# Three GCN layers of a graph network: a blanked bank and one add per slot, scaling moved behind the sum

## The chip, the cores and the metric

The kernel runs on one core of a Trainium2 chip. The metric is device time in microseconds (us) of one execution, median of three; lower is better. Engines are called TensorE (PE, its weight loads PEld), VectorE (DVE), ScalarE (ACT), GpSimd (POOL) and SyncE (SP, which here only issues DMA transfers).

## The reference, cut to what matters

Four blocks work on 50,000 nodes of 128 features and 25,000 edges: three GraphSAGE layers, three GCN layers, an edge MLP and an attention layer. Each takes `relu(layernorm(x))` and adds its result to x. The change concerns the GCN block, and the tail of the SAGE block that feeds it:

```python
deg = segment_sum(ones, dst)           # with a self loop on every node
dinv = rsqrt(deg); norm = dinv[src] * dinv[dst]
def layer(x, W, b):
    h = x @ W
    return segment_sum(h[src] * norm[:, None], dst) + b
residual = x @ Wr + br
h = relu(layer(x, W0, b0)) + residual
h = relu(layer(h, W1, b1))
h = relu(layer(h, W2, b2))
```

## The kernel before, in words

Edges are sorted by target once. Nodes lie in 98 blocks (NB) of 512 rows; a block is a tile of 128 partitions x 4 rows x 128 features, 256 KB. Edges lie in 196 chunks of 128 (NC). A list made by `plan` pairs each chunk with the row groups that its targets touch: 588 pairs, handled four at a time, which gives 147 **slots**. Of each pair the product of a 128x128 one-hot matrix with a chunk of gathered rows gives the contribution of that chunk to one row group (128 rows). A table in SBUF (`tabs`) holds for each pair the place in the ring of chunks (read by TensorE), the place in the ring of sums (read by VectorE) and how many chunks must have landed.

`conv_layer` (line 1236) is one layer; sage0, sage1, sage2, gcn0, gcn1 and gcn2 are six calls of it. Its engines:

- GpSimd gathers chunk after chunk of table `T_in` from DRAM into `G`, a ring of 16 (line 1297).
- SyncE issues per step the one-hot tile of a slot (line 1317), the block of `S_in` that seeds the sums (the "own rows", `prefill`, line 1128), and the loads and stores of the blocks that are being finished. It takes them in program order; each waits on its semaphores, and those behind it wait too.
- TensorE, `work`: loads four registers (places in `G`) and one more (chunks needed), waits until the adds of the slot before last are done (two PSUM banks `psS`), and makes four products (line 1399, shown as 8 matmuls, since an fp32 product takes two), each with `start=True`, into its own quarter of the bank. In the opening, and in sage2 throughout, three products of a constant (line 1391, "fillers") are put ahead.
- VectorE, `add`: four instructions per slot, 128x128 each (line 1466), `AG = psS * WS + AG`, where `WS` is the scale of the target (1/deg or dinv) per pair, to a place read from four registers. Each waits for the one before it.

`AG` is a ring of 56 blocks (RB). A block is complete 49 to 51 slots after its rows were seeded; so a layer has an **opening** of 51 slots (OPEN) with nothing but slots, and then a **steady** stretch of 98 steps, each with one slot and the finishing of one block. `sweep` writes this out: every engine runs a list of (lag, count, function); at step s it calls function f for item s - lag, in the order of the list. TensorE's sweep is unrolled, those of the others are loops. An engine takes its instructions in order, so a wait in one function holds up all that stand behind it.

The finishing of block b, by layer:

- gcn0: `turn` transposes the sum (line 1412), ScalarE `evacuate` adds the bias and takes the relu (1568), TensorE `project` multiplies the kept input with Wr (1419), VectorE `add_res` adds it (1482), TensorE `multiply` by W1 (1431), ScalarE `take` makes `To = dinv * psO` (1616) and `So = dinv2 * psO` (1627), and SyncE stores T and S (1132). The staging tiles To and So are rings of two: `take` of block b+2 waits until the stores of block b have landed. SyncE stores at step b + OPEN + 7, behind that step's one-hot load (waits for the slot four back), own-row load and `load_g` (waits for the `add_res` three blocks later).
- gcn1: the same without the residual; VectorE `take_bias` makes So from To and the next layer's bias row (1535).
- gcn2: ScalarE takes the relu of the finished sum (1581, Z), VectorE adds it to x (1497), takes the statistics (1504, 1510, 1517, 1519) around ScalarE's square root (1588), and ScalarE applies the layer norm (1599). x and h are stored. There is no product behind the sum.
- sage2: leaky relu and join on VectorE, the same norm, then transpose, evacuate, product with W0 and the two copies To and So on ScalarE; four stores (x, GT, T, S).

## Time and profile before

| | |
|---|---|
| median of 3 runs | 8188.31 us (8181.11 to 8188.47) |
| profiled execution | 8168.03 us, span 8166.3 us |
| TensorE's granted clock, mean | 0.874 of full |
| busy | PE 6020.0 (74%), PEld 4238.6, DVE 5142.1 (63%), ACT 3086.1, POOL 3575.4 |
| sage2's steady stretch | about 2890 to 3512 us |
| gcn0 | first gather 3525.7 us, opening to about 3650, steady to 4097 |
| gcn1 | first gather 4100.5 us, opening to about 4230, steady to 4612 |
| gcn2 | opening to about 4741 us, steady to 5222 |

The stages were found from the first and last start of each tile's instructions. A window row gives for a stretch the busy time and the number of instructions of each engine, then the clock that TensorE was granted (1.00 is 2.4 GHz, 0.50 is 1.2 GHz), the mean busy share of the 16 DMA engines and what they moved. In the timeline a bracket tells how long the engine had been idle and whose event ended that. Divided by the instructions that one step makes on VectorE (4 in an opening, 5 in gcn0, 8 in gcn1, 15 in gcn2, 16 in sage2), the count of a window gives the steps in it.

### The profile page before, as it was taken

How to read it: one execution, taken by the hardware profiler on the slowest of the kernel's cores; microseconds unless marked ns; L12 is line 12 of the kernel's file. 1: busy time of each engine (PE TensorE's matmuls, PEld its weight loads, DVE VectorE, ACT ScalarE, POOL GpSimd, SP SyncE). 2: the span in 40 equal slices, each digit the busy share in tenths (PEclk: the TensorE clock that was granted, in tenths of full speed). 3: DMA queues.
4: the chain of work that ended last, by engine and by line, in shares of the span. 5: the costliest groups of instructions: out<-in, count | busy, mean ns of one | idle time of the engine just before them, and what ended most of it. 6: DMA issues, size and time to landing. Idle time of an engine off the chain costs nothing. (4 is left out here: it accounts for less than half of the span.)

```text
span 8166.3 us, 156189 instructions
## 1 busy us (share of the span) xinstructions
PE 6020.0 (74%) x31021; PEld 4238.6 (52%) x31118; DVE 5142.1 (63%) x17972; ACT 3086.1 (38%) x7991; POOL 3575.4 (44%) x3847
## 2 busy tenths in 40 slices
PE   6769977687979766667766744599999962334998
PEld 1334423566857645545656543488887632223554
DVE  7968779787757666644456667444444335555998
ACT  1522215442513157725614334323232420002887
POOL 1633316354343322142243332245454027776999
PEclk9989969899999988889999965699999975555999
DMA  5033310488788788778777787566665972222554
GB/s 207 1 130 122 119 74 1 167 295 265 264 269 280 240 290 287 256 246 292 247 254 249 249 284 250 189 193 188 192 188 170 328 263 59 60 59 81 164 166 136
DMA packets 885583, 1587.16 MB, mean 194 GB/s; under 512 B 128087, under 2 KB 234482, under 8 KB 884104
## 3 DMA queue, kind: packets, MB, share of 16 engines
q1 hardware_dynamic: 608358, 1158.24, 42.0%
q0 software_dynamic: 109888, 241.89, 11.2%
q10 hardware_dynamic: 167010, 182.94, 6.3%
q8 instruction: 172, 2.82, 0.2%
q14 instruction: 155, 1.27, 0.1%
HBM read 890.73 MB, written 694.61 MB: 194 GB/s over the span
## 5 line engine op out<-in xcount | busy, mean ns | idle before, releaser
L1297 POOL DMA_INDIRECT gcn_G<-T,by_dstother x588 | 559.7, 952 | 1180.6 <-PE gcn_psS L1399 757.9
L1297 POOL DMA_INDIRECT sage_G<-T,by_dstother x588 | 579.1, 985 | 1074.0 <-PE sage_psS L1399 757.0
L1466 DVE SCALAR_TENSOR_TENSOR gcn_AG<-gcn_psS,WS_dinv,gcn_AG 128x128 f32 x1764 | 618.3, 350 | 467.3 <-DVE gcn_AG L1466 248.2
L1466 DVE SCALAR_TENSOR_TENSOR sage_AG<-sage_psS,WS_inv,sage_AG 128x128 f32 x1764 | 617.9, 350 | 462.9 <-DVE sage_AG L1466 220.4
L1399 PE MATMUL gcn_psS<-gcn_G,gcn_OH 128*128 x3528 | 593.1, 321 | 379.2 <-DVE gcn_AG L1466 339.8
L1399 PEld LDWEIGHTS gcn_psS<-gcn_G,gcn_OH 128*128 128x128 f32 x3528 | 529.2, 225 | 464.8 <-issue 443.4
L881 PE MATMUL e_psS<-e_msg,e_same 128*128 128x136 f32 x392 | 156.3, 502 | 585.9 <-issue 430.8
L1755 ACT ACTIVATE mlp_HT<-mlp_psH,m_b 128x512 f32<-128x512 f32 x392 | 269.4, 687 | 772.5 <-PE mlp_psH L1704 772.5
L1399 PEld LDWEIGHTS sage_psS<-sage_G,sage_OH 128*128 128x128 f32 x3528 | 462.7, 196 | 128.5 <-issue 96.9
L1399 PE MATMUL sage_psS<-sage_G,sage_OH 128*128 x3528 | 489.6, 283 | 32.3 <-POOLq L1290 19.4
L1704 PEld LDWEIGHTS mlp_psH<-ident,mlp_R 128*128 128x128 f32 x3136 | 412.8, 192 | 188.3 <-issue 188.3
L1679 POOL DMA_INDIRECT mlp_R<-PRE,ridx x392 | 421.1, 1074 | 192.7 <-issue 110.0
L1737 DVE TENSOR_TENSOR mlp_X<-mlp_psO,mlp_X 128x512 f32<-128x512 f32 x98 | 67.7, 691 | 601.6 <-PE mlp_psO L1715 601.6
L881 PEld LDWEIGHTS e_psS<-e_msg,e_same 128*128 128x128 f32 x392 | 98.2, 311 | 644.3 <-issue 635.9
L1704 PE MATMUL mlp_psH<-ident,mlp_R 128*128 128x128 f32 x3136 | 414.1, 275 | 0.0
L1226 PE MATMUL sage_psO<-s_w,sage_hT 128*128 128x256 f32 x1568 | 380.9, 386 | 41.4 <-ACT sage_So L1623 24.9
L1701 PE MATMUL mlp_psH<-mlp_hT,m_w 128*128 128x512 f32 x784 | 403.0, 596 | 3.9 <-DMA mlp_R<-PRE,ridx 3.9
L778 POOL DMA_INDIRECT e_G<-KV,by_dstother x196 | 192.9, 984 | 413.6 <-SPq L769 348.7
L1715 PE MATMUL mlp_psO<-m_w,mlp_HT 128*128 128x128 f32 x3136 | 366.0, 275 | 0.0
L1616 ACT ACTIVATE gcn_To<-gcn_psO,dinv 128x128 f32<-128x128 f32 x784 | 223.8, 370 | 374.0 <-DMA T<-gcn_To 131.3
L1715 PEld LDWEIGHTS mlp_psO<-m_w,mlp_HT 128*128 128x128 f32 x3136 | 358.0, 192 | 0.0
L922 POOL DMA_INDIRECT pre_G<-in_edge_attr_dram,by_srcother x196 | 202.0, 1031 | 328.7 <-PE pre_psT L989 279.1
(375 smaller groups left out, 15351.8 us busy)
## 6 DMA issues: line engine op xcount, KB each, us to landing
gcn_OH<-OH SPq DMA_DIRECT2D x441, 256.0 KB
sage_AG<-S SPq DMA_DIRECT2D x294, 256.0 KB
T<-sage_To SPq DMA_DIRECT2D x294, 256.0 KB
S<-sage_So SPq DMA_DIRECT2D x294, 256.0 KB
sage_OH<-OH SPq DMA_DIRECT2D x294, 256.0 KB
gcn_AG<-S SPq DMA_DIRECT2D x294, 256.0 KB
PRE<-pre_rows SPq DMA_DIRECT2D x49, 1024.0 KB
T<-gcn_To SPq DMA_DIRECT2D x196, 256.0 KB
```

The costliest lines, as they stand in the source:

```text
L881: ins = nc.tensor.matmul(psS[s][0:EC, 0:W], same[:, s, :], values, start=True, stop=first)
L922: pool.indirect_dma_start(out=G[g % 2][:, m, :], out_offset=None, in_=table, in_offset=bass.IndirectOffsetOnAxis(ap=t["other"][:, c:c + 1] ...
L1226: last = nc.tensor.matmul(psO[2 * s + m // 2][:, m % 2 * 2 * D:(m % 2 + 1) * 2 * D], hT[:, s, m * P:(m + 1) * P], w, start=True, stop=True)
L1297: pool.indirect_dma_start(out=G[:, c % RG * D:(c % RG + 1) * D], out_offset=None, in_=T_in[:, :], in_offset=bass.IndirectOffsetOnAxis(ap=b ...
L1399: last = nc.tensor.matmul(psS[s][:, m * P:(m + 1) * P], OH[:, it.mod(4), m * P:(m + 1) * P], G[:, bass.ds(at[m], D)], start=True, stop=True)
L1466: nc.vector.scalar_tensor_tensor(here, psS[s][:, m * P:(m + 1) * P], WS[:, bass.ds(it.lin(SUB, m), 1)], here, ALU.mult, ALU.add)\
L1616: last = nc.scalar.activation(To[:, s, m, :], psO[s][:, m * P:(m + 1) * P], ACT.Copy, scale=k["dinv"][:, bass.ds(it.lin(SUB, m), 1)])
L1679: pool.indirect_dma_start(out=R[:, s % RL, m, :], out_offset=None, in_=pre, in_offset=bass.IndirectOffsetOnAxis(ap=k["ridx"][:, c:c + 1], ...
L1701: nc.tensor.matmul(psH[g][:, :], k["m_w1"][:, 0, g * P:(g + 1) * P], hT[:, u % 2, :], start=True, stop=True)
L1704: last = nc.tensor.matmul(psH[g][:, m * P:(m + 1) * P], R[:, u % RL, m, g * P:(g + 1) * P], k["ident"][:, :], start=False, stop=True, skip ...
L1715: last = nc.tensor.matmul(psO[s][:, m * P:(m + 1) * P], HT[:, s, g, m * P:(m + 1) * P], k["m_w2"][:, g, :], start=g == 0, stop=g == HG - 1)
L1755: nc.scalar.activation(HT[:, u % 2, g, :], psH[g][:, :], ACT.Relu, bias=k["m_b1"][:, g:g + 1]).then_inc(relud1, 1)
```

## The change

`conv_layer` keeps the three SAGE layers. The three GCN layers get a function of their own, `conv_slots`:

- the products of a slot land in one bank at the place of their row group counted from the slot's first one; two pairs of the same row group land on each other and are summed by the bank. All four have `start=False`, and the bank is blanked first by ScalarE (`blank`, a copy of zeros, 128x512, bf16 from SBUF), as the first item of ScalarE's step; TensorE waits for it;
- VectorE adds the whole bank to the ring in one instruction (`add`, 128x512, no scale) and reads one register instead of four. The ring has one block more, folded onto its first block once (`fold`);
- dinv is no longer applied per pair but once per finished block: by VectorE in gcn0 and gcn1 (`scale`, 128x512), by ScalarE in gcn2 (`scale_row`, four ReLUs of 128x128 with a scale, instead of one of 128x512);
- the own rows are then the table T itself: sage2 and gcn0 no longer make `So` nor store S. gcn1 still does (So = To + sqrt(deg) x bias row);
- TensorE loads eight registers at once (four places in `G`, four in the bank); the register with the chunks needed is read after the wait for the blanked bank and, in the opening, after the fillers, which are two instead of three and multiply zeros (`zb`);
- the stages behind the sum move by one step or more: scale and transpose at OPEN + 1; `evacuate` and `take` stand one step later than the TensorE stage that feeds them; in gcn2 root moves from OPEN + 2 to OPEN + 4 (now behind `stats` of the same step order) and apply from OPEN + 4 to OPEN + 6; the stores move by one;
- `plan` makes the places in the bank, and drops the table of dinv per pair with its transposes, products and copies.

```diff
+def conv_slots(nc, k, name, by_dst, T_in, S_in, weight, ...):
+        AG = ph.sb("AG", [P, (RB + 1) * BLK])
...
+                def prefill(it):
+                    it.wait(sp, freed, 1, 1 - RB)
+                    it.wait(sp, added, 1, -3)
+                    load_rows(sp, ring(it)..., S_in, it, pre[it.mod(4)])
...
+                if nxt:
+                    stages += [(OPEN + (11 if ends else 8), NB, store_next)]
...
+                def work(it):
+                    s = it.mod(2)
+                    _, places = nc.values_load_multi_w_load_instructions(
+                        tabs[32:33, bass.ds(it.lin(2 * SUB), 2 * SUB)], ...)
+                    it.wait(pe, blanked, 1, 1)
+                    if it.first < OPEN:
+                        for _ in range(2):
+                            nc.tensor.matmul(psS[s][:, :], k["filler"][:, 0:P], k["zb"][:, :], start=False,
+                                             stop=True, skip_group_check=True)
+                    need = pe.value_load(tabs[64:65, bass.ds(it.lin(), 1)], min_val=1, max_val=NC)
+                    it.wait_ring(pe, oh)
+                    pe.wait_ge(arrived, need)
+                    for m in range(SUB):
+                        here = psS[s][:, bass.ds(to[m], P)] if m else psS[s][:, 0:P]
+                        last = nc.tensor.matmul(here, OH[...], G[:, bass.ds(at[m], D)],
+                                                start=False, stop=True, skip_group_check=True)
+                    last.then_inc(done, 1)
...
+                    lag = OPEN + 5 if ends else OPEN + 1
+                    stages += [(lag, NB, turn)]
...
+                def add(it):
+                    at = dve.value_load(tabs[0:1, bass.ds(it.lin(SUB), 1)], min_val=0, max_val=RB * SUB * D - D)
+                    it.wait(dve, done, 1, 1)
+                    it.wait(dve, added, 1, 0)
+                    here = AG[:, bass.ds(at, BLK)]
+                    nc.vector.tensor_tensor(here, here, psS[s][:, :], ALU.add).then_inc(added, 1)
+
+                def scale(it):
+                    complete(dve, it)
+                    it.wait(dve, turned, 1, -1)
+                    nc.vector.tensor_tensor(A[:, s, :, :], ring(it)..., weight[...].broadcast_to([P, SUB, D]),
+                                            ALU.mult).then_inc(scaled, 1)
...
+                stages = [(0, 1, pad), (2, SLOTS, add), (OPEN + RB, 1, fold)]
+                if not ends:
+                    stages += [(OPEN + 1, NB, scale)]
+                if proj:
+                    stages += [(OPEN + 3, NB, add_res)]
+                if ends:
+                    stages += [(OPEN + 2, NB, join), (OPEN + 3, NB, stats), (OPEN + 4, NB, invert)]
...
+                def blank(it):
+                    it.wait(act, added, 1, -1)
+                    nc.scalar.activation(psS[it.mod(2)][:, :], k["zb"][:, :], ACT.Copy).then_inc(blanked, 1)
...
+                def scale_row(it):
+                    complete(act, it)
+                    it.wait(act, joined, 1, -1)
+                    for m in range(SUB):
+                        last = nc.scalar.activation(Z[:, s, m, :], ring_tile(it, m), ACT.Relu,
+                                                    scale=weight[:, bass.ds(it.lin(SUB, m), 1)])
+                    last.then_inc(scaled, 1)
...
-                    if row_bias is not None:
-                        return
-                    if two:
...
-                    else:
-                        for m in range(SUB):
-                            last = nc.scalar.activation(So[:, s, m, :], psO[s][:, m * P:(m + 1) * P], ACT.Copy,
-                                                        scale=k["dinv2"][:, bass.ds(it.lin(SUB, m), 1)])
-                    last.then_inc(outS, 1)
+                stages = [(0, SLOTS, blank)]
                 if ends:
+                    stages += [(OPEN + 1, NB, scale_row), (OPEN + 4, NB, root), (OPEN + 6, NB, apply)]
                 if nxt:
+                    lag = OPEN + 5 if ends else OPEN + 1
+                    stages += [(lag + 1, NB, evacuate), (lag + (3 if proj else 2), NB, take)]
...
+        conv_layer(nc, k, "sage2", by_dst, T[0], S[0], inv, g_w(0), T_out=T[1], gT_out=GT, x_in=a["x"], x_out=X1)
+        conv_slots(nc, k, "gcn0", by_dst, T[1], T[1], dinv, bias=k["g_b"][:, 0:1], w_next=g_w(1), T_out=T[0],
+                   w_res=g_w(3), res_bias=k["g_b"][:, 2:3], gT_in=GT)
```

## Rows read from the trace of the kernel before

**Rows 1.** Windows by stage: stretch, us, busy us (x count) per engine, PEclk, DMA share, GB/s.

```profile
2890.00:3512.00 622.00, 378.56 (x2140) 317.56 (x2169) 391.13 (x1546) 431.83 (x1349) 111.42 (x111) 0.83 0.80 269
3535.00:3650.00 115.00, 82.31 (x530) 62.35 (x537) 68.63 (x196) 0.00 (x0) 69.19 (x74) 0.99 0.85 260
3650.00:3830.00 180.00, 141.47 (x875) 107.65 (x876) 86.68 (x206) 101.00 (x327) 53.49 (x57) 0.97 0.92 306
3830.00:4097.00 267.00, 207.03 (x1276) 157.50 (x1276) 123.47 (x286) 168.21 (x555) 56.79 (x60) 0.97 0.77 251
4230.00:4420.00 190.00, 127.98 (x860) 113.17 (x860) 108.34 (x342) 72.03 (x207) 56.12 (x59) 0.92 0.79 254
4420.00:4612.00 192.00, 142.00 (x1072) 125.70 (x1072) 136.12 (x437) 97.41 (x283) 53.73 (x56) 0.99 0.75 245
4741.00:4980.00 239.00, 102.59 (x409) 88.07 (x408) 166.97 (x731) 111.16 (x282) 66.55 (x69) 0.52 0.86 285
4980.00:5222.00 242.00, 93.18 (x360) 80.14 (x360) 165.08 (x737) 120.07 (x307) 45.07 (x48) 0.50 0.68 221
```

**Rows 2.** Timeline, gcn1, opening: start, us, what, [idle before <- releaser].

```profile
4162.56 0.82 PE L1391 MATMUL gcn_psS<-filler 128*128 128x512 bf16 x3 [0.60 <-DVE gcn_AG L1466]
...
4162.93 0.35 DVE L1466 SCALAR_TENSOR_TENSOR gcn_AG<-gcn_psS,WS_dinv,gcn_AG 128x128 f32 x1 [0.43 <-DVE gcn_AG L1466]
...
4163.22 1.05 PE L1399 MATMUL gcn_psS<-gcn_G,gcn_OH 128*128 x8
```

**Rows 3.** Waits, 3650 to 4090 us: who, released by whom, us in total, times, longest.

```profile
ACT gcn_To L1616 <- DMA S<-gcn_So: 123.2, 64, 4.7
```

**Rows 4.** Timeline, gcn0, steady stretch, ScalarE and SyncE's queue.

```profile
3903.47 1.14 ACT L1616 ACTIVATE gcn_To<-gcn_psO,dinv 128x128 f32<-128x128 f32 x4 [2.01 <-DMA S<-gcn_So]
...
3905.48 0.74 ACT L1568 ACTIVATE gcn_hx<-gcn_psT,g_b 128x512 f32<-128x512 f32 x1
...
3907.90 0.35 SPq L1132 DMA_DIRECT2D T<-gcn_To  x1
...
3908.35 0.38 SPq L1132 DMA_DIRECT2D S<-gcn_So  x1
...
3912.75 1.14 ACT L1616 ACTIVATE gcn_To<-gcn_psO,dinv 128x128 f32<-128x128 f32 x4 [3.10 <-DMA S<-gcn_So]
```

**Rows 5.** Timeline, gcn1, a store of the table and the ScalarE work released by it.

```profile
4511.53 0.33 SPq L1132 DMA_DIRECT2D T<-gcn_To  x1
...
4514.49 1.14 ACT L1616 ACTIVATE gcn_To<-gcn_psO,dinv 128x128 f32<-128x128 f32 x4 [2.08 <-DMA T<-gcn_To]
```

**Rows 6.** Timeline, gcn2, steady stretch: VectorE's step ends and begins, ScalarE beside it.

```profile
4905.49 0.16 DVE L1519 SCALAR_TENSOR_TENSOR gcn_nm<-gcn_mv,gcn_rs 128x4 f32<-128x4 f32 x1
...
4905.63 1.63 ACT L1599 ACTIVATE gcn_Hn<-gcn_X,gcn_nm,gcn_rs 128x128 f32<-128x128 f32 x4
...
4906.72 0.35 DVE L1466 SCALAR_TENSOR_TENSOR gcn_AG<-gcn_psS,WS_dinv,gcn_AG 128x128 f32 x1 [1.08 <-issue]
```

**Rows 7.** Timeline, sage2, a slow step and a quick one: VectorE's moments, ScalarE's roots.

```profile
3132.36 0.34 ACT L1588 ACTIVATE sage_sd<-sage_mv,eps 128x4 f32<-128x4 f32 x1
...
3136.33 0.38 DVE L1510 BATCH_NORM_AGGREGATE sage_mv<-sage_st 128x2 f32<-128x6 f32 x4 [0.18 <-DVE sage_st L1504]
...
3139.24 0.34 ACT L1588 ACTIVATE sage_sd<-sage_mv,eps 128x4 f32<-128x4 f32 x1
...
3197.86 0.34 ACT L1588 ACTIVATE sage_sd<-sage_mv,eps 128x4 f32<-128x4 f32 x1
...
3202.81 0.38 DVE L1510 BATCH_NORM_AGGREGATE sage_mv<-sage_st 128x2 f32<-128x6 f32 x4 [0.19 <-DVE sage_st L1504]
...
3203.47 0.34 ACT L1588 ACTIVATE sage_sd<-sage_mv,eps 128x4 f32<-128x4 f32 x1
```

**Rows 8.** Costliest groups, 4741 to 5222 us: busy us, mean ns, idle before.

```profile
L1581 ACT ACTIVATE gcn_Z<-gcn_AG 128x512 f32 (+1 forms) x98 | 60.1, 613 | 134.5 <-DVE gcn_AG L1466 132.5 <-DVE gcn_X L1497 2.1
```

**Rows 9.** Costliest groups of the page: busy us, mean ns, idle before.

```profile
L1737 DVE TENSOR_TENSOR mlp_X<-mlp_psO,mlp_X 128x512 f32<-128x512 f32 x98 | 67.7, 691 | 601.6 <-PE mlp_psO L1715 601.6
```

More of the change, by code:

```diff
@@ L532, in plan @@
         psF = [ph.ps(f"psF{x}", [P, 512]) for x in range(2)]
-        psW = [ph.ps(f"psW{x}", [P, 512]) for x in range(2)]
+        psW = ph.ps("psW", [P, 512])
         ps = [ph.ps(f"ps{x}", [P, 512]) for x in range(4)]
@@ L632, in _ @@
                                                    ALU.mult, ALU.add)
[L633 to L635 removed]
+                    last = nc.vector.tensor_copy(k["WS_inv"][:, cols], ps[2 + h][:, 0:HT])
                 ch.link(last)
@@ L674, in _ @@
                                          stop=x == 1)
-                    for x in range(2):
-                        bank = (ps[2 + h], psW[h])[x]
-                        for g in range(4):
-                            last = nc.tensor.matmul(bank[:, 0:HT], wT[:, x, g, :], ind[:, g, cols],
-                                                    start=g == 0, stop=g == 3)
+                    for g in range(4):
+                        last = nc.tensor.matmul(ps[2 + h][:, 0:HT], wT[:, g, :], ind[:, g, cols], start=g == 0,
+                                                stop=g == 3)
                 last.then_inc(picked, 1)
@@ L1388, in work @@
                     it.wait(pe, added, SUB, -SUB)
-                    if it.first < OPEN or ends and nxt:
+                    if it.first < OPEN or ends:
                         for _ in range(3):
@@ L1435, in _ @@
                 stages = [(0, SLOTS, work)]
-                if nxt:
-                    lag = OPEN + 4 if ends else OPEN
-                    stages += [(lag, NB, turn)]
-                    if proj:
-                        stages += [(lag, NB, project)]
-                    stages += [(lag + (2 if inner or proj else 1), NB, multiply)]
+                lag = OPEN + 4 if ends else OPEN
+                stages += [(lag, NB, turn), (lag + (2 if inner else 1), NB, multiply)]
                 sweep(pe, stages, loop=False)
@@ L1629, in take @@
-                    last.then_inc(outS, 1)
-                stages = []
+                stages = [(0, SLOTS, blank)]
                 if ends:
-                    if not sage:
-                        stages += [(OPEN, NB, relu_row)]
-                    stages += [(OPEN + 2, NB, root), (OPEN + 4, NB, apply)]
+                    stages += [(OPEN + 1, NB, scale_row), (OPEN + 4, NB, root), (OPEN + 6, NB, apply)]
                 if nxt:
-                    lag = OPEN + 4 if ends else OPEN
-                    stages += [(lag, NB, evacuate), (lag + (2 if inner or proj else 1), NB, take)]
@@ L1639, in _ @@
-                sweep(act, stages, cuts=[OPEN + RB], unroll=8 if ends else 4)
+                    lag = OPEN + 5 if ends else OPEN + 1
+                    stages += [(lag + 1, NB, evacuate), (lag + (3 if proj else 2), NB, take)]
+                sweep(act, stages, cuts=[OPEN + RB + 1], unroll=8 if ends else 4)
 RM = 8
```

455 lines of the change are left out of this document (330 added, 125 removed).

## The prediction

> **What bounds the kernel now.** I first cut the span into stages, since the change touches only sage2's steady stretch and the three GCN layers, and read each by its window row [rows 1]. VectorE's count gives the steps: sage2 1546/16 = 96.6 in 622 us, 6.4 us each. A GCN opening has 196/4 = 49 slots in 115 us, 2.35 each; the other two look alike. gcn0's steady stretch: 206/5 = 41.2 steps in 180 us (4.37) while own rows are still loaded, then 286/5 = 57.2 in 267 (4.67). gcn1: 342/8 = 42.8 in 190 (4.44), then 437/8 = 54.6 in 192 (3.52). gcn2: 48.7 in 239 (4.90), then 49.1 in 242 (4.92). No engine is full in any of them: TensorE in gcn0 has 3.57 us of work per step (141.5/41.2 = 3.43, 207.0/57.2 = 3.62). What sets each step is a circle through several engines, and the timelines show which.
>
> *Opening.* Adds start 0.51 us apart and the first of the next slot 0.43 us after the last; TensorE, with 0.82 us of fillers and 1.05 of products, stood idle 0.60 us for them [rows 2]. VectorE's four chained adds are the pace.
>
> *gcn0.* ScalarE's `take` waited 123.2 us in 64 waits for a store of So to land [rows 3]. The circle runs over two steps: take starts 3903.47, relu hx 3905.48, then `add_res`, which `load_g` waits for and the stores queue behind, T issued 3907.90, S 3908.35, and the take two blocks on starts at 3912.75 when S has landed [rows 4]. That is 2.01 + 0.74 + 1.69 + 0.45 + 4.40 = 9.3 us for two steps, 4.6 each: the window's value.
>
> *gcn1.* The same circle without S: T issued 4511.53, the waiting take at 4514.49, 2.96 later [rows 5]. Between that and the 4.40 of gcn0 I use 3.6 for its second half and 4.0 under the heavier load of the first.
>
> *gcn2.* VectorE. Its step ends at 4905.65 and the next add starts at 4906.72: 1.07 us of nothing but register loads, then four adds. ScalarE has slack [rows 6].
>
> *sage2.* ScalarE in a ring with TensorE. A step takes 3139.24 - 3132.36 = 6.88 us in one stretch and 3203.47 - 3197.86 = 5.61 in another, and such stretches alternate. VectorE's moments were done 2.53 us before the root that uses them in the slow step (3136.71 to 3139.24), 0.28 us before it in the quick one [rows 7]. The mean clock is 0.83 [rows 1].
>
> **The change part by part.**
>
> *The second table of sage2* (So and its store) goes. Four copies cost 1.00 us (eight take 2.01 in gcn0 [rows 4]), which ScalarE loses per step. But behind ScalarE stands a second circle, work to adds to moments to root to apply to transpose, and its slack over two steps is the 0.28 and 2.53 us above. So a quick step falls by 0.14, to 5.47, and a slow one by the whole 1.0, to 5.88. Half and half: 5.67 against 6.25. 98 x 0.6 = **-59 us**; ends: -35 (slack as small as in the quick stretches for most steps) and -85 (all steps quick).
>
> *Openings.* VectorE needs one add: a sum of a PSUM bank and SBUF, 128x512, costs 0.69 us [rows 9]. Per two slots the new circle is blank 0.61 (a 128x512 ScalarE pass from SBUF [rows 8]), fillers 2 x 0.27 and 0.1 of issue, products 1.05, add 0.69 and three handovers of 0.1: 3.3, or 1.65 per slot. TensorE alone needs 0.54 + 1.05 + about 0.3 = 1.9. A slot moves 256 + 256 + 1.33 x 64 = 597 KB, which at the best rate seen, 306 GB/s [rows 1], takes 1.95. I take 2.08. (2.35 - 2.08) x 50 x 3 = **-40 us**, ends -10 and -60.
>
> *gcn0 steady.* The circle becomes take 1.00 (four copies), blank 0.61, hx 0.74, then 1.69 to T's issue, T to the next take 4.0 (S needed 4.40): 8.04, or 4.02. The 0.45 for S's issue and 1.00 for So go, 0.61 comes. VectorE's scale (0.69) and add (0.69 for 1.9) hide in its idle half. TensorE's 3.57 plus 0.5 of gaps gives 4.07; I take 4.1 against a mean of 4.55: 98 x 0.45 = **-44 us**. Ends: 3.9 (-64) and 4.4 (-15).
>
> *gcn1 steady.* Here the order costs something. T's store at SyncE's step b + OPEN + 8 stands behind the one-hot load that waits for slot b + OPEN + 4; that slot waits for its blank, which on ScalarE stands **behind** take of block b. Before, no slot waited for ScalarE. Circle over two steps: take 1.00, blank 0.61, handover 0.1, the register read after the wait 0.3, products 1.15, two issues 0.8, handover 0.1, landing 3.6 = 7.66, or 3.83 against 3.52: +0.31 x 55 = +17 us. In the first half an add and the own-row load join (0.8) and landing is 4.0: 8.9, or 4.45, as now. **+18 us**; ends -15 and +40.
>
> *gcn2 steady.* VectorE drops from four adds and 1.07 of register loads to 0.69 and about 0.4. Now ScalarE: blank 0.61, scale_row between 1.0 (pace of To) and 1.63 (pace of Hn, two pointers), root 0.2, apply 1.63: 3.4 to 4.1. And since root and invert now fall in one step, a circle of one step: blank 0.61, scale_row 1.3, root 0.3 [rows 7], invert 0.35 (two instructions like the 0.16 of [rows 6]), register and wait 0.5, add 0.69, handovers 0.2 = 3.95. While own rows load, a step moves 5 x 256 + 85 = 1365 KB, at 306 GB/s 4.46 us. So 4.46 for 48.7 steps, 4.0 for 49.1: -21 - 45 = **-66 us**, ends -35 and -85.
>
> *Unknown operations.* No row has a product written to a PSUM place held in a register: it lies between the pace of now (8 matmuls in 1.05 us) and no overlap at all (8 x 0.275 = 2.2). I take the first, as the moving operand's place comes from a register already. A register read behind a met wait: between 0 and VectorE's 1.07 for four; 0.3 taken.
>
> *The rest.* `plan` loses 16 matmuls (some 5 us at its slow start) and gains three short operations: -4 us. One step more per layer's opening and two at gcn2's end: +9.
>
> Sum: -59 - 40 - 44 + 18 - 66 - 4 + 9 = **-186 us**. The profiled execution, 8168, becomes 7982; it lies 20 under the median, so the median becomes 8188 - 186 = 8002.
>
> Two rules of the Trainium skill bear on this and the sum does without them. In gcn0 the clock was 0.97 with TensorE busy 78%, in gcn2 0.50 with 42% [rows 1]. The Trainium skill, "TensorE: Matmul & The Clock Gate", section "HAM oscillation — how this bites in real kernels", warns that bursts with waits between them put the engine back to half clock; by it, a TensorE that waits for a blank at each slot could fall, which is a rival below. The other: with own rows gone in gcn0's second half the DMA share fell from 0.92 to 0.77 but a step took 4.67 instead of 4.37 us [rows 1]. The Trainium skill, "DMA: Bandwidth & Descriptors", section "Latency and other measured facts", says that a lighter load on DRAM shortens the fixed cost of a transfer; by it landing would shrink with the S stores, say from 4.0 to 3.0, and gcn0's circle would fall to 3.5, where TensorE's 4.07 still holds it. The trace does not bear it out, and the sum stays.
>
> **The rivals.**
>
> *A. ScalarE as gatekeeper.* Every slot now waits behind whatever `take` waits for. If landings thus stop all four engines, gcn0 gains nothing, gcn1 goes to 4.7 and 4.1 (+43), openings give -20, gcn2 -40, sage2 -40: -57, some 8130. For it: the 123 us of landing waits. Against: in gcn0 and gcn1 the wait already reached TensorE through `multiply`, two steps later.
>
> *B. Slower: products to register-held places don't overlap.* +1.15 us of TensorE per slot. Openings: 0.54 + 2.2 + 0.3 = 3.1 against 2.35, +113. gcn0: 5.2 against 4.55, +64. gcn1: half of 1.15 on its circle, +74. gcn2 at half clock: 4.4 + 0.6 = 5.0, +10. With sage2 -59 and +5 of the rest: +207, 8395. It decides from about 0.55 us per slot, where the sum is zero. Against: the operand's place is a register now and 8 matmuls still take 1.05.
>
> *C. The clock falls to half in gcn0 and gcn1.* TensorE's 3.57 and 2.8 us per step become 6.8 and 5.3, a step 7.0 and 5.6; even if only gcn1 falls, 98 x 1.7 = 167 us are lost and the time is 8170. Against: TensorE's share of a step rises in gcn0.
>
> *D. More than the sum.* sage2 quick throughout (-85), openings at the DMA floor (-60), landings 1 us shorter (gcn0 -64, gcn1 -15), gcn2 -85: about -300, 7890.
>
> **How the numbers follow.** Forecast 0.61, A 0.19, B 0.08, C 0.05, D 0.07. The ends of the terms don't fall together; the forecast's own range is 7935 to 8085. With a part of A and D: 7910 to 8130 holds 0.8. A change under 0.2% (16 us) is what a measurement here can't tell from none. Faster: forecast, A, D and little of C: 0.88. Within: 0.04. Slower: B and part of C: 0.08.
>
> **What would show it.** sage2: no So, steps near 5.5 to 5.9, VectorE's moments right ahead of the roots. Openings: 2.1 per slot, 8 products in 1.05. gcn0: the take still released by T's landing, 4.1 per step. gcn1: its second half slower, with products released by the blank. gcn2: ScalarE over 85% busy, 4.46 then 4.0. Wrong if gcn0 and gcn1 both lengthen (A), if 8 products take 2 us (B), if the clock in gcn0 or gcn1 reads 0.5 (C).

## The result and the profile after

The changed kernel takes 8157.76 us (median; 8149.15 to 8168.58), the kernel before 8183.24 us (8178.66 to 8188.47): a ratio of 0.9968, 95% interval 0.9957 to 0.9979. It gains 25 us where 186 were forecast, and 8157.76 lies outside the range. The profiled execution after is 8154.9 us long, 11 us shorter than the profiled one before, which lay some 15 us under the median of 8183. So the two traces account for 11 us.

The layers are cut at their first gather on GpSimd. Three such rows of the timeline after (start, us, what, [idle before <- releaser]):

```profile
3976.11 0.94 POOL L1634 DMA_INDIRECT gcn_G<-T,by_dstother  x1 [55.73 <-POOLq L126]
...
4538.99 0.94 POOL L1634 DMA_INDIRECT gcn_G<-T,by_dstother  x1 [56.10 <-POOLq L126]
...
5215.16 0.95 POOL L1957 DMA_INDIRECT mlp_R<-PRE,ridx  x1 [84.94 <-POOLq L126]
```

gcn1 is 4538.99 - 3976.11 = 562.9 us long, gcn2 676.2. The same difference for each layer, in each kernel of this document (us; "opening" is gcn0's, from its first gather to ScalarE's first `evacuate`, shown as hx; "early read" and the other names are explained with the experiments):

```
kernel                         sage0  sage1  sage2   gcn0   gcn1   gcn2  opening
before                         500.1  489.8  771.7  574.8  515.0  608.8   128.3
after                          481.9  491.3  722.9  519.9  562.9  676.2   131.5
before, sage2's part alone     496.6  489.8  719.2  572.6  513.6  613.9   126.5
after + early read             492.2  487.8  718.6  509.1  513.5  676.7   130.4
after + four places            492.8  487.5  720.7  517.1  560.1  558.3   131.6
after + early read, zero prod. 486.5  488.9  717.0  492.1  498.4  566.0   130.5
after + one read               486.6  489.3  723.8  490.1  496.1  656.8   111.5
after + blank last in gcn2     487.5  489.3  719.0  515.8  562.8  557.4   132.3
zero product + four places     489.9  490.4  725.2  493.2  507.4  533.6   130.3
all four edits                 486.4  490.0  722.9  473.7  477.9  496.3   109.7
all four, SAGE reads once too  491.3  485.0  719.9  474.4  468.2  493.4   109.3
three reads, nine numbers      485.7  489.1  720.2  518.4  523.7  684.8   137.8
three reads, seventeen numbers 484.9  489.4  719.4  539.7  554.4  710.0   165.5
```

So the change gave 49 us in sage2 and 55 in gcn0, and took 48 in gcn1 and 67 in gcn2. The rest is sage0, 18 us shorter, and its start, 4 us earlier. Nine further executions built on the changed kernel show sage0 at 485 to 493 and the two built on the kernel before at 497 and 500: about 10 us are the changed code's, whose cause was not followed, and the rest is scatter. Most layers whose code two kernels share agree within 5 us, but some differ by up to 10 (gcn1 498.4 and 507.4 with the zero product), so smaller differences of one layer are not read here without a second sign.

The stages after, by the window view (stretch, us, busy us (x count) of PE, PEld, DVE, ACT, POOL, then PEclk, DMA share, GB/s), which answer to [rows 1]:

```profile
2770.00:3410.00 640.00, 419.71 (x2553) 337.89 (x2553) 441.20 (x1658) 320.76 (x908) 167.03 (x169) 0.89 0.79 258
3480.00:3580.00 100.00, 74.69 (x430) 46.80 (x428) 29.40 (x43) 25.29 (x43) 58.89 (x63) 1.00 0.84 265
3600.00:3820.00 220.00, 184.49 (x1195) 148.69 (x1195) 112.00 (x164) 121.19 (x324) 74.02 (x74) 0.98 0.83 263
3840.00:3970.00 130.00, 112.92 (x749) 91.34 (x747) 66.89 (x98) 76.24 (x208) 29.46 (x28) 0.99 0.68 206
4120.00:4300.00 180.00, 110.52 (x692) 105.66 (x693) 84.44 (x209) 79.42 (x213) 45.03 (x47) 0.83 0.69 221
4320.00:4530.00 210.00, 141.50 (x1054) 132.51 (x1053) 126.15 (x320) 118.60 (x320) 56.24 (x56) 0.93 0.66 214
4680.00:4900.00 220.00, 78.17 (x304) 67.14 (x302) 105.74 (x451) 131.97 (x375) 49.99 (x52) 0.50 0.73 239
4950.00:5130.00 180.00, 67.85 (x264) 58.35 (x263) 90.07 (x386) 114.07 (x324) 42.73 (x44) 0.50 0.64 204
```

The reader is to see that nothing is full in gcn1 and gcn2: DMA share is 0.64 to 0.73 where it was 0.68 to 0.86, and in gcn2 ScalarE is at 60 to 63% and not at the 85% foreseen. Engines wait for each other more than before.

From the page after, the costliest groups (busy us, mean ns of one | idle before it, released by):

```profile
L1725 PE MATMUL gcn_psS<-gcn_G,gcn_OH 128*128 x3528 | 615.4, 328 | 625.6 <-issue 508.9
L1782 DVE TENSOR_TENSOR gcn_AG<-gcn_AG,gcn_psS 128x512 f32 x441 | 303.3, 688 | 596.9 <-PE gcn_psS L1725 503.2
L1859 ACT ACTIVATE gcn_psS<-zb 128x512 f32<-128x512 bf16 x441 | 268.0, 608 | 502.0 <-DVE gcn_AG L1782 490.8
```

The add costs 688 ns (691 foreseen [rows 9]) and the blank 608 (613 [rows 8]). But TensorE stood 509 us ahead of the products with "issue" as the reason: its own program, not another engine. The place is seen in gcn1, ScalarE's blank and the products that wait for it:

```profile
4414.31 0.62 ACT L1859 ACTIVATE gcn_psS<-zb 128x512 f32<-128x512 bf16 x1
...
4416.27 1.15 PE L1725 MATMUL gcn_psS<-gcn_G,gcn_OH 128*128 x8 [1.71 <-issue]
```

The blank ends at 4414.93 and the products start 1.34 us later; in gcn2 the same gap is 1.07 us (below). Between them TensorE's program has the read of `need`, the count of gathers, into a register, and two waits to which the trace puts no time. The read stands behind the wait for the blank. The eight products themselves take 1.15 us.

In an opening, TensorE's timeline:

```profile
3523.12 0.59 PE L1718 MATMUL gcn_psS<-zb,filler 128*128 128x512 bf16 x2
3524.17 1.15 PE L1725 MATMUL gcn_psS<-gcn_G,gcn_OH 128*128 x8 [0.46 <-issue]
3525.43 0.59 PE L1718 MATMUL gcn_psS<-zb,filler 128*128 128x512 bf16 x2
```

A slot takes 2.31 us, as before (2.35). VectorE's four chained adds are gone and the pace is the same.

And one step of gcn2 after:

```profile
4850.36 0.69 DVE L1782 TENSOR_TENSOR gcn_AG<-gcn_AG,gcn_psS 128x512 f32 x1 [0.91 <-issue]
...
4851.08 0.60 ACT L1859 ACTIVATE gcn_psS<-zb 128x512 f32<-128x512 bf16 x1 [2.10 <-DVE gcn_AG L1782]
...
4851.62 1.26 ACT L1877 ACTIVATE gcn_Z<-gcn_AG,dinv 128x128 f32 x4
...
4852.75 2.07 PE L1725 MATMUL gcn_psS<-gcn_G,gcn_OH 128*128 x8 [3.98 <-issue]
4852.79 0.28 ACT L1885 ACTIVATE gcn_sd<-gcn_mv,eps 128x4 f32<-128x4 f32 x1
...
4852.98 1.63 ACT L1896 ACTIVATE gcn_Hn<-gcn_X,gcn_nm,gcn_rs 128x128 f32<-128x128 f32 x4
...
4854.71 0.18 DVE L1829 RECIPROCAL gcn_rs<-gcn_sd 128x4 f32<-128x4 f32 x1 [1.71 <-ACT gcn_Hn L1896]
4854.92 0.16 DVE L1831 SCALAR_TENSOR_TENSOR gcn_nm<-gcn_mv,gcn_rs 128x4 f32<-128x4 f32 x1
4856.55 0.69 DVE L1782 TENSOR_TENSOR gcn_AG<-gcn_AG,gcn_psS 128x512 f32 x1 [1.47 <-issue]
```

This is a closed circle of 6.19 us: add, blank, Z, root, Hn, reciprocal, shift, 1.47 us of idle with VectorE's register read in it, next add. Each link starts within 0.1 us of the end of the one before. The mean step in gcn2 is (676.2 - 127.7 of opening)/98 = 5.60 us, against 4.93 before. The wait view of 4750 to 5150 us (us, times, longest) shows both joints:

```profile
ACT gcn_psS L1859 <- DVE gcn_AG L1782: 153.0, 71, 2.9
DVE gcn_rs L1829 <- ACT gcn_Hn L1896: 118.5, 70, 2.1
```

`invert` of block b writes its two places only when Hn of b-2 has been made, and `apply` now stands at OPEN + 6, so Hn of b-2 belongs to ScalarE's very step. In the kernel before the order was the other way, the shift at 4905.49 and then Hn at 4905.63 [rows 6]: there `invert` needed the Hn of the step before. And ScalarE's step begins with the blank, which waits for VectorE's add of the same step; `scale_row` alone needs only the add of the step before.

### The profile page after: what moved, and what is told of

Its sections match the earlier page's. It is cut to its first block and busy times, and to the rows that moved or that the text cites. A ratio compares the mean times of both kernels' runs of the same rounds, so it can differ in the third digit from the quotient of the medians.

```text
span 8154.9 us, 152625 instructions
## 1 busy us (share of the span) xinstructions
PE 6010.2 (74%) x30945; PEld 4219.5 (52%) x30945; DVE 4964.4 (61%) x16851; ACT 3206.8 (39%) x7942; POOL 3590.9 (44%) x3847
## 5 line engine op out<-in xcount | busy, mean ns | idle before, releaser
L1725 PE MATMUL gcn_psS<-gcn_G,gcn_OH 128*128 x3528 | 615.4, 328 | 625.6 <-issue 508.9
L1782 DVE TENSOR_TENSOR gcn_AG<-gcn_AG,gcn_psS 128x512 f32 x441 | 303.3, 688 | 596.9 <-PE gcn_psS L1725 503.2
L1859 ACT ACTIVATE gcn_psS<-zb 128x512 f32<-128x512 bf16 x441 | 268.0, 608 | 502.0 <-DVE gcn_AG L1782 490.8
```

The costliest lines, as they stand in the source:

```text
L1725: last = nc.tensor.matmul(here, OH[:, it.mod(4), m * P:(m + 1) * P], G[:, bass.ds(at[m], D)], start=False, stop=True, skip_group_check=True)
L1782: nc.vector.tensor_tensor(here, here, psS[s][:, :], ALU.add).then_inc(added, 1)
```

## The experiments

Every kernel below starts from the changed one unless it says otherwise. The diffs are shortened, and some of their lines tell in words what several lines of code do.

**sage2's part alone.** The kernel before without sage2's second table: gcn0 loads its own rows from T.

```diff
-    row store of So, its waits and four copies in every SAGE layer
+    the same only where S_out is given; sage2 gets no S_out
-    conv_layer(nc, k, "gcn0", by_dst, "gcn", T[1], S[1], ...)
+    conv_layer(nc, k, "gcn0", by_dst, "gcn", T[1], T[1], ...)
```

gcn0's own rows come from T with another scale, so its sums are not the reference's.

> The kernel before, with only sage2's second table left out: no So copy, no store of S, and gcn0 takes its own rows from T (the scale of its own rows is thus left out; shapes and work of gcn0 are unchanged). Theory (sage2's part alone brings what the trace shows, and the conv_slots part as a whole loses): -45 to -60 us against the kernel before, all in sage2, gcn0 to gcn2 as before. Then the GCN part of the change is +20 to +35. Rival (the gain in sage2 comes with the later layers' memory traffic or is noise of placement): less than 20 us.

Measured 8128.84 us (8121.31 to 8144.3), ratio 0.994 (0.9924 to 0.9957): -55. sage2 went from 771.7 to 719.2, the GCN layers stayed. So this part of the forecast (-59) holds, and all the rest of the change cost 8158 - 8129 = 29 us where it was to bring 127: in the table its GCN layers are 1759.0 - 1700.1 = 59 us longer, against which stand sage0 and its start.

**The read ahead of the wait.**

```diff
+                    need = pe.value_load(tabs[64:65, bass.ds(it.lin(), 1)], min_val=1, max_val=NC)
                     it.wait(pe, blanked, 1, 1)
                     ...
-                    need = pe.value_load(tabs[64:65, bass.ds(it.lin(), 1)], min_val=1, max_val=NC)
```

> The changed kernel with one line moved: TensorE reads the register with the chunks needed ahead of its wait for the blanked bank, as the kernel before did, and not behind it. Theory (a register read behind a met wait costs some 1.05 us, as in gcn2 after, where the blank ends at 4857.87 and the products start at 4858.94): the products start 0.3 us or less behind the blank; an opening slot falls from 2.31 to about 2.05 us (-39 us in three openings), gcn1's step from 4.40 to about 3.9 (-50), gcn0 0 to -15, and gcn2 doesn't move, since its circle doesn't go through TensorE. Sum -90 to -110 against the changed kernel. Rival (it is the eight register loads ahead of the wait, or the products' register-held places in PSUM, that cost the time): nothing moves, within 10 us. Rival (ScalarE's blank as such is the limit): openings stay at 2.3, gcn1 above 4.3.

Measured 8099.59 us (8097.69 to 8107.71), ratio 0.9901 (0.9884 to 0.9917): 58 less than the changed kernel, less than the 90 to 110 expected. gcn1 gave back 49, all that it had lost, gcn0 11, the openings (39 expected) and gcn2 nothing. In gcn1 the blank and the products stand thus:

```profile
4402.42 0.62 ACT L1859 ACTIVATE gcn_psS<-zb 128x512 f32<-128x512 bf16 x1
...
4403.17 1.15 PE L1725 MATMUL gcn_psS<-gcn_G,gcn_OH 128*128 x8 [1.69 <-ACT gcn_psS L1859]
```

0.13 us from the blank's end to the products, released by the blank. In gcn2 the gap closed too, from 1.07 to 0.14 us, and bought nothing: the products are not on its circle.

**Four places for reciprocal and shift.** rs and nm get four places, so that `invert` waits for Hn of four blocks before.

```diff
-            sd, rs, nm = (ph.sb(x, [P, 2, SUB]) ...)
+            sd: 2 places; rs, nm: 4 places, indexed by it.mod(4)
-                    it.wait(dve, normed, 1, -1)
+                    it.wait(dve, normed, 1, -3)
```

> The changed kernel with rings of four in gcn2 for the two vectors of the norm (rs, nm), which VectorE makes and ScalarE's apply reads, so that VectorE waits for the apply of four blocks back instead of two. Theory (in gcn2 the invert of block b waits for the apply of b-2, which the move to OPEN + 6 puts into the same ScalarE step, so blank, scale_row, root, apply, invert, register read and add stand in one circle of one step, 5.5 us): a steady step of gcn2 falls to 4.2 to 4.7, that is -80 to -120 us in gcn2 and nothing elsewhere. Rival (VectorE's register read ahead of the add or ScalarE's own 3.7 us of work with its handovers sets the step): gcn2 stays above 5.2 and the whole moves less than 30 us.

Measured 8037.31 us (8024.41 to 8039.15), ratio 0.9817 (0.98 to 0.9833): -120, and all of it in gcn2, 676.2 to 558.3. The window there, and the end of one VectorE step with the start of the next:

```profile
4700.00:5100.00 400.00, 178.96 (x693) 153.74 (x691) 251.92 (x1091) 322.43 (x912) 101.97 (x103) 0.50 0.85 278
```

```profile
4901.26 0.69 DVE L1783 TENSOR_TENSOR gcn_AG<-gcn_AG,gcn_psS 128x512 f32 x1 [1.02 <-issue]
...
4904.21 0.16 DVE L1833 SCALAR_TENSOR_TENSOR gcn_nm<-gcn_mv,gcn_rs 128x4 f32<-128x4 f32 x1
4905.40 0.69 DVE L1783 TENSOR_TENSOR gcn_AG<-gcn_AG,gcn_psS 128x512 f32 x1 [1.03 <-issue]
```

The same step is now 4.1 us (adds at 4901.26 and 4905.40). TensorE's clock is 0.50 as before, so the long step of gcn2 was not the clock's doing. What is left is VectorE's register read, 1.03 us of idle ahead of these adds.

**Zero product instead of the blank**, with the early read: TensorE writes zeros with a product of zb (start=True), ScalarE blanks nothing.

```diff
-                    it.wait(pe, blanked, 1, 1)
+                    it.wait(pe, added, 1, -1)
+                    for z in range(2 if it.first < OPEN else 1):
+                        nc.tensor.matmul(psS[s], filler, zb, start=z == 0, ...)
-                stages = [(0, SLOTS, blank)]
+                stages = []
```

> need_early, and the bank is blanked by TensorE itself with a product of zeros (128x512, start=True) in place of ScalarE's copy; TensorE waits for the add of the slot before last. Two such products per slot in the opening, one in the steady stretch. Theory (a slot stands behind ScalarE's take, which waits for a store to land, and this costs on top of the register read): gcn1's step falls below need_early's, to 3.5 to 3.7, gcn2 loses blank's 0.6 us from its circle (5.5 to 4.9), openings as in need_early or 0.1 less; sum -150 to -190 against the changed kernel. Rival (the blank costs nothing once the register is read early, and TensorE has no room for 0.3 us more per slot): equal to need_early or 10 to 30 us slower, gcn0 most.

Measured 7961.38 us (7956.43 to 7970.79), ratio 0.9733 (0.9717 to 0.9749): 138 less than with the early read alone and 196 less than the changed kernel, a little over the 150 to 190 expected. gcn0 -17, gcn1 -15, gcn2 -111. In gcn2 that is 1.1 us per step where the blank itself lasts 0.6, the 0.6 that the expectation had counted. Either the blank is dear by its length, or by what it drags along; the next kernel tells.

**The blank last.** ScalarE's blank stays, but in gcn2 it stands at the end of the step.

```diff
-                stages = [(0, SLOTS, blank)]
+                stages = [] if ends else [(0, SLOTS, blank)]
                 if ends:
                     stages += [..scale_row, root, apply..]
+                    stages += [(0, SLOTS, blank)]
```

> The changed kernel, but in gcn2 alone ScalarE blanks the bank at the end of its step instead of at its head. Theory: a blank at the head waits for VectorE's add of the same step, and so drags Z, the root and Hn behind it into a circle of one step (add, blank, Z, root, Hn, reciprocal, register read, add: 6.2 us early in gcn2); at the end of the step Z needs only the add of the step before. gcn2 falls from 676 to 560 to 575 us, the whole to 8045 (8030 to 8060), the other layers as they are. Rival: the blank costs gcn2 no more than its own 0.6 us of ScalarE, wherever it stands: gcn2 stays within 15 us of 676 and the time within 15 us of 8158.

Measured 8038.36 us (8034.74 to 8043.85), ratio 0.9818 (0.9801 to 0.9834): -119, gcn2 557.4, the others unchanged. The same work, at the end of ScalarE's step:

```profile
4850.87 1.65 ACT L1896 ACTIVATE gcn_Hn<-gcn_X,gcn_nm,gcn_rs 128x128 f32<-128x128 f32 x4 [1.37 <-DMA HA<-gcn_Hn]
...
4852.43 0.58 ACT L1859 ACTIVATE gcn_psS<-zb 128x512 f32<-128x512 bf16 x1
...
4852.95 1.26 ACT L1877 ACTIVATE gcn_Z<-gcn_AG,dinv 128x128 f32 x4
...
4854.45 0.69 DVE L1782 TENSOR_TENSOR gcn_AG<-gcn_AG,gcn_psS 128x512 f32 x1 [1.46 <-issue]
```

Z starts 1.50 us before the add of its step; in the changed kernel it started 0.6 us after that add's end. The circle now takes two steps. It was cut in three ways, by the place of the blank, by its removal and by two more places for the reciprocal, and each shortened gcn2 by 111 to 119 us: one circle, and one cut opens most of it.

**One read.** The count goes into the unused fifth number of the slot's eight places (`plan` writes it there), and the second read is left out.

```diff
+                ch.link(nc.vector.tensor_scalar(places(1)[:, :, 0], ct[32:33, ...][:, :, SUB - 1],
+                                                float(NC - 1), 1.0, ALU.min, ALU.add))
-                    need = pe.value_load(tabs[64:65, ...])
+                    need = places[SUB], held within 1 and NC
```

> The count of gathers that a slot needs is written into the table row of its places (in plan), so that TensorE reads eight numbers at once and nothing else: one register read per slot instead of two, and none behind the blank. Theory: with the second read TensorE's own program is the pace of an opening, two reads of about 1.0 us each and what it hands out, 2.33 us per slot in every variant so far; with one read the opening falls to what TensorE's matmuls and the DMA need, some 2.0 per slot, -17 us per GCN layer, and gcn1 gets back the 49 us that the early read gave: 8050 us (8035 to 8065), first hx of gcn0 some 112 us after its first gather instead of 131. Rival: the opening is held by the transfers (DMA share 0.84): it stays at 131 us and the whole at the 8100 of the kernel with the early read.

Measured 8051.51 us (8048.3 to 8055.81), ratio 0.9832 (0.9816 to 0.9848), 48 less than the early read, and the first hx 111.5 us after the first gather instead of 130.4. The openings of gcn1 and gcn2 fell likewise, to 109.0 and 107.0. The window of gcn0's opening and TensorE in it:

```profile
3480.00:3560.00 80.00, 65.89 (x421) 47.33 (x420) 28.77 (x43) 25.26 (x42) 51.22 (x55) 1.00 0.97 323
```

```profile
3503.31 0.60 PE L1722 MATMUL gcn_psS<-zb,filler 128*128 128x512 bf16 x2 [0.23 <-issue]
3503.75 1.05 PE L1728 MATMUL gcn_psS<-gcn_G,gcn_OH 128*128 x8
3504.89 0.60 PE L1722 MATMUL gcn_psS<-zb,filler 128*128 128x512 bf16 x2
```

The DMA share is 0.97 at 323 GB/s, and a slot takes 1.58 us when its rows are there (the median of the opening is 1.66, and 2.33 in the changed kernel): now the transfers hold the opening. What held it at 2.3 was TensorE's program.

**Zero product and four places.** The two edits above together.

> The zero product of TensorE with the early read, and four places for reciprocal and shift (rs, nm). Theory: with the blank gone gcn2 (566 us) is still held in part by the reciprocal's wait for Hn of two nodes blocks before; four places give it about 35 us, 7925 (7910 to 7940). Rival: VectorE, with about 3.0 us of work and an exposed register read of 1.0 us per step, is full at 4.0 us whichever circle is cut: gcn2 555 to 566, 7950 to 7961.

Measured 7937.27 us (7922.43 to 7946.51), ratio 0.9686 (0.9668 to 0.9704). gcn2 533.6, a step of (533.6 - 123.9)/98 = 4.18 us: 32 us less than with the zero product alone, where the theory had 35 and the rival at most 11. The time lies within the theory's 7910 to 7940, at its upper end.

**All four edits.** Zero product, four places, one read, and in gcn2 VectorE issues the statistics passes ahead of the add.

```diff
-                stages = [(0, 1, pad), (2, SLOTS, add), ...] + join, stats, invert
+                stages = [(0, 1, pad), bn_stats of stats, (2, SLOTS, add), ...] + join, bn_aggr of stats, invert
```

> Zero product, four places, one register read of TensorE, and in gcn2 VectorE issues the statistics passes ahead of the add, so that the add's register read runs beside 0.87 us of work. Theory: both reads are what is left: openings -50 us in all and gcn2 down by up to 0.85 us per step until the transfers (share 0.85 in the kernel with four places) hold it, to about 520: 7850 us (7820 to 7890). Rival: the reads hide nothing, transfers hold openings and gcn2 alike: within 15 us of the kernel with zero product and four places.

Measured 7841.34 us (7828.35 to 7853.48), ratio 0.957 (0.9552 to 0.9588): 346 us under the kernel before (8187.18, measured beside it) and 316 under the changed one. The end of one VectorE step and the start of the next, and the windows of gcn0's opening and of gcn2:

```profile
4756.68 0.16 DVE L1838 SCALAR_TENSOR_TENSOR gcn_nm<-gcn_mv,gcn_rs 128x4 f32<-128x4 f32 x1
4756.76 0.87 DVE L1819 BATCH_NORM_STATS2 gcn_st<-gcn_X 128x6 f32<-128x128 f32 x4
...
4757.79 0.69 DVE L1785 TENSOR_TENSOR gcn_AG<-gcn_AG,gcn_psS 128x512 f32 x1 [0.16 <-issue]
```

```profile
3480.00:3560.00 80.00, 65.70 (x417) 46.71 (x418) 28.18 (x41) 0.00 (x0) 51.58 (x55) 1.00 0.97 320
4530.00:4890.00 360.00, 202.89 (x828) 168.84 (x828) 246.68 (x1105) 272.06 (x821) 116.43 (x119) 0.55 0.95 318
```

The register read that left VectorE idle for 1.03 us leaves 0.16 when 0.87 us of work is handed out ahead of it. gcn2's step goes from 4.18 to (496.3 - 105.8)/98 = 3.98 us, at a DMA share of 0.95 and 318 GB/s: its transfers are what is nearly full now. This kernel joins one read and the new order, and what the order gave alone was not measured.

**SAGE reads once too.** Was VectorE's chain the pace of the old openings at all, if TensorE's reads give the same 2.3 us? The SAGE layers still have both: four chained adds and two reads. The read goes, the chain stays.

> The kernel with all four edits, and in the SAGE layers too TensorE reads the count with the places, one register read per slot; those layers still add a slot with four chained operations of VectorE, as the GCN layers of the kernel before did. Theory (VectorE's chain of four adds, 2.3 us per slot, held the old openings, and TensorE's two reads of 1.0 us would have held them at the same pace): the openings of sage1 and sage2 stay at 129 us (first gather to first work on a node block), the whole within 10 us of 7841. Rival (TensorE's two reads alone held the old openings too, VectorE's chain only followed): sage1's and sage2's openings fall by 15 to 20 us each as the GCN ones did, 7841 - 35 = 7806 us.

Measured 7837.72 us (7832.98 to 7844.5), ratio 0.9582 (0.9565 to 0.9599): no change. sage1's first hx came 128.8 us after its first gather (2380.6 - 2251.8), 129.4 in the kernel with all four. TensorE still waits there for VectorE:

```profile
2321.75 0.82 PE L1377 MATMUL sage_psS<-filler 128*128 128x512 bf16 x3 [0.60 <-DVE sage_AG L1441]
```

The chain of adds holds such an opening by itself, as the prediction read it in the GCN layers before. Directly beneath, at the same pace by chance, lay TensorE's two reads, to which the change itself added four numbers per slot.

**What a read is paid by.** Two kernels, both with the early read. In the first the eight places are read as two reads of four, in the second all eight are read twice and half of each read is used. The count is a further read in both.

```diff
-                    places = read(8 numbers); at, to = places[0:4], places[4:8]
+                    at, to = read(4 numbers), read(4 numbers)                # three reads, 9 numbers
+                    at, to = read(8 numbers)[0:4], read(8 numbers)[4:8]      # three reads, 17 numbers
```

> The kernel with the early read, but the eight places are read as two reads of four numbers: three register reads of TensorE per slot instead of two, nine numbers as before. Theory (each read has a fixed price of about 1 us, nearly whatever it brings): the opening goes from 2.33 to 3.2 to 3.3 us per slot, first hx of gcn0 175 to 180 us after its first gather instead of 130, each opening 45 to 50 us longer; in the steady stretches TensorE's extra 1 us costs gcn0 too (it is busy 80% there): the whole at 8300 us or more. Rival (the price goes by the number of registers): the opening stays at 130 us and the whole within 20 us of 8100. By the Trainium skill, Runtime: NRT & Kernel Launch, section Instruction fetch mechanics, a load costs about 200 ns per register even for bulk, which is this rival.

> The kernel with the early read, but all eight places are read twice and half of each read is used: three reads of 8, 8 and 1 numbers per slot, seventeen numbers against the nine of two reads (2.33 us per slot) and the nine of three reads (2.46). Theory by the number (a read costs some 0.13 us and each number some 0.18 more, from 2.46 - 2.33 and from 9 numbers in about 1.9 us): three reads of 17 numbers make the opening 2.46 + 8 x 0.18 = 3.9 us per slot, the first hx of gcn0 some 208 us after its first gather. Rival by the read (numbers are nearly free, a third read behind two others costs 0.13 us): 2.46 per slot, 138 us, and the whole within 15 us of 8134.

Measured 8134.37 us (8125.31 to 8135.31), ratio 0.9932 (0.991 to 0.9955), and 8207.87 us (8196.27 to 8216.58), ratio 1.0032 (1.0021 to 1.0043). The openings of gcn0 took 137.8 and 165.5 us. TensorE's timeline of each, first with nine numbers:

```profile
3520.35 0.60 PE L1719 MATMUL gcn_psS<-zb,filler 128*128 128x512 bf16 x2 [0.96 <-issue]
...
3522.82 0.60 PE L1719 MATMUL gcn_psS<-zb,filler 128*128 128x512 bf16 x2 [0.98 <-issue]
```

and with seventeen:

```profile
3522.76 1.05 PE L1725 MATMUL gcn_psS<-gcn_G,gcn_OH 128*128 x8
...
3525.76 1.05 PE L1725 MATMUL gcn_psS<-gcn_G,gcn_OH 128*128 x8
```

Pace per slot: 2.33 us with two reads of nine numbers, 2.33 + (137.8 - 130.4)/50 = 2.48 with three, and 3.0 with three reads of seventeen. A further read costs 0.15 us and a further number (165.5 - 137.8)/50/8 = 0.07. Neither theory had it: a fixed microsecond per read is refuted by the first kernel, 0.18 per number by the second, and nearly free numbers too. The Trainium skill, "Runtime: NRT & Kernel Launch", section "Instruction fetch mechanics", says that such a load takes about 200 ns per register even in bulk. It speaks of launch code that reads from HBM; in this kernel, which reads from SBUF, a number more cost 70 ns. And a single number behind a met wait cost not 0.2 us but 1.07 - 0.13 = 0.94 (the gaps from blank to products: 1.07 is the median of gcn2 after, and the shortest of gcn1 is 1.06; 0.13 is the median of gcn1 with the early read). A read thus has a latency near 1 us that shows where its value is waited for, while further ones in a row add little. That picture leaves much over: by it the removed read was worth 0.15 + 0.07 = 0.22 us per slot. The opening gave (130.4 - 111.5)/50 = 0.38 although the transfers took over, and TensorE's median slot fell by 2.33 - 1.66 = 0.67. Why the second read costs so much more than the third stays open.

## Why the prediction was wrong

Some 161 us of the forecast 186 did not come. gcn2 holds 132 of them, the openings 40 and gcn1 28; gcn0 and sage0 gave more than foreseen. By part:

**sage2, -59:** right. The layer fell by 49 in the changed kernel and by 52.5 with this part alone. The mechanism is there too: the roots stood 6.27 us apart in the mean before and stand 5.78 apart with this part alone (6.25 and 5.67 foreseen), steps of 6.5 us and more fell from 45 of 97 to 3, and VectorE's moments now end right ahead of most roots.

**Openings, -40:** measured +3.2, +1.8 and +1.8 us, in all +7, which is the one step more per opening that stood under the rest. The failed step is "TensorE alone needs 0.54 + 1.05 + about 0.3". The 0.3 were to hold a slot's issue and register reads; with two reads it is 0.7, and TensorE needs 2.3, the very pace from which the change was to free it. The chain of adds was rightly named as the old pace [rows 2], as the SAGE layers show. Of the other bounds the transfers' 1.95 was right: without the second read the opening goes to 1.93. The blank circle's 1.65 never held it and was not tested by itself.

**gcn0, -44:** the right mechanism, somewhat more. The take is still released by T's landing alone (120.1 us in 66 waits in 3600 to 3900 us, where S had 123.2 [rows 3]), and the step is (519.9 - 131.5)/98 = 3.96 us against the 4.1 foreseen: -58. Two terms were mis-sized. The 4.1 was set by TensorE's "3.57 plus 0.5 of gaps"; in the two windows after it has 184.49/(164/3) = 3.4 and 112.92/(98/3) = 3.5 us of work per step. The circle's 4.02 had T's way to the take two blocks on as 4.0. Five in a row took 3.06 to 3.92 us, 3.55 in the mean, and 82 takes between 3600 and 3965 us about 3.8; the shortest of the five, in gcn0's timeline after:

```profile
3903.33 0.36 SPq L1132 DMA_DIRECT2D T<-gcn_To  x1
...
3906.39 1.14 ACT L1907 ACTIVATE gcn_To<-gcn_psO,dinv 128x128 f32<-128x128 f32 x4 [1.36 <-DMA T<-gcn_To]
```

**gcn1, +18:** right in sign, short in size: a step went from 3.93 to 4.40 us, +46. The circle through the blank and the read is there, but its charge for the blank does not show in the layer's time: with the read moved, and the blank still behind `take`, gcn1 is back at 513.5 against 515.0. And the first half was to stay at 4.45. VectorE's counts, six per step now, give 180/(209/6) = 5.17 us there and 210/(320/6) = 3.94 in the second half (3.83 foreseen); with the early read 180/(246/6) = 4.39 and 160/(273/6) = 3.52, as before the change. Missed is the term "register read behind a met wait", taken as 0.3 from bounds of 0 to 1.07. It was 0.94, and moving it gave 49 us. The bound was in hand, VectorE's 1.07 us between two steps [rows 6], but it was read as the price of four values and scaled down to one. It was a latency, which doesn't scale. Part of the 46 may be TensorE's clock: 0.83 and 0.93 in gcn1's two halves against 0.92 and 0.99 [rows 1], and 0.89 and 1.00 with the early read, whose windows are:

```profile
4120.00:4300.00 180.00, 118.80 (x820) 111.40 (x820) 100.65 (x246) 91.23 (x245) 53.06 (x55) 0.89 0.79 250
4310.00:4470.00 160.00, 111.36 (x899) 102.98 (x898) 109.97 (x273) 101.99 (x274) 47.62 (x46) 1.00 0.72 238
```

The Trainium skill, "TensorE: Matmul & The Clock Gate", section "HAM oscillation — how this bites in real kernels", says that bursts with waits between them put the engine back to half clock; the fall and the recovery agree, but the clock's share in the 46 wasn't measured by itself. Rival C, a granted clock of 0.5 in gcn0 or gcn1, did not come.

**gcn2, -66:** wrong in sign, +66, and the largest miss, 132 us. The prediction wrote down a circle of one step, blank, scale_row, root, invert, register, add, 3.95 us. It is there, but Hn (1.63) belongs to it, and the read with its wait is 1.0 to 1.5 us and not 0.5: 3.95 + 1.65 + 0.5 to 1.0 = 6.1 to 6.6, and the trace shows 6.19. Left out was the question what `invert` itself waits for. Its wait for Hn of b-2 stands in the code and had slack as long as that Hn was made one step earlier; moving `root` and `apply` put it into the same step. And the blank at the head of that step tied it to VectorE's add. With either joint opened gcn2 takes 557 to 566 us.

**plan, -4:** the first gather of sage0 came 4.4 us earlier. What sage0 itself gave was not foreseen.

**The rivals.** B did not come: eight products to places in registers take 1.05 to 1.15 us, and the 2.07 in gcn2, at a clock of 0.50, is what they took there before. A, ScalarE as gatekeeper, had gcn1's size (+43) and gcn2's true culprit, a step of ScalarE that waits at its head for another engine; but it put the wait at the landings of `take`, and there is no `take` in gcn2. It foresaw gains in the openings and gcn2 that did not come, and none in gcn0, which gave 58. That the kernel became faster at all rests on sage2: without its 55 us the change is a loss of 29.

## What to carry to other kernels

When a step is moved by one place in an engine's program, list every wait that the moved operation releases, and ask in which step the waiting operation now stands; a wait that falls into the same step on both sides closes a circle, and ring places or the order within the step open it again at no price seen in these runs. Read registers ahead of the wait, in one read, with work handed out before them: a read is short in a row of reads and 1 us where its value is waited for. And when a bottleneck is removed, work out the next one down from its own rows, reads and issue included; here it lay at the same 2.3 us.

## What the runs showed of the hardware

- A register read from SBUF: 0.94 us on TensorE behind a met wait; 0.9 to 1.5 us of idle on VectorE between short operations, and 0.16 behind 0.87 us of work; 0.15 for a third read and 0.07 for one number more in a row, but 0.67 of TensorE's slot for the second read.
- Eight products that add onto a bank at columns held in registers take 1.05 to 1.15 us, as at fixed columns before. Zeroing the bank by a product instead of ScalarE's 0.60 us pass shortened gcn0 by 17 and gcn1 by 15 us (by 16 and 6 in the kernel with four places too), though TensorE is the busiest engine there.
- gcn2's step went from 5.6 to 4.4 us with TensorE's clock at 0.50 (1.2 GHz) both times: the low clock beside the long step was not the cause of the 1.2 us between them.
- Openings reached 323 GB/s at a DMA share of 0.97, above the 306 taken as the best rate.
